# First cross-attention: the copy of the values into their block layout moved from VectorE to ScalarE

**Trace summary.** One profiled execution on the slowest core, in us unless ns is written; L12 is line 12 of the kernel. 1 busy time (PEld: TensorE's weight loads), 2 busy tenths in 40 slices (PEclk: granted clock), 3 DMA queues, 4 the chain that ended last, 5 costly groups with the idle time before them and its releaser, 6 DMA issues. The chain is left out here.

```text
span 2681.7 us, 43771 instructions
## 1 busy us (share of the span) xinstructions
PE 2429.0 (91%) x13232; PEld 1510.9 (56%) x13244; DVE 2192.6 (82%) x3891; ACT 1777.7 (66%) x3501; POOL 1926.2 (72%) x1779
## 2 busy tenths in 40 slices
PE   7969999989979997899999999999989999998575
PEld 5646666656659984344444444443458787886232
DVE  5979999956645554999999999999867777777897
ACT  7847777753323336788888888887546555564997
POOL 5528999947756666799999999998636666666244
PEclk9978999989989998999999999999999999999656
DMA  5921111001128869455555555555532323322001
GB/s 152 423 107 23 23 23 23 16 12 44 43 65 237 230 188 225 162 208 199 190 202 201 206 186 207 192 215 193 199 84 82 91 83 92 87 83 67 13 25 28
DMA packets 241032, 343.66 MB, mean 128 GB/s; under 512 B 46721, under 2 KB 185494, under 8 KB 219938
## 3 DMA queue, kind: packets, MB, share of 16 engines
q1 hardware_dynamic: 217138, 316.34, 35.8%
q0 software_dynamic: 22080, 23.75, 3.8%
q10 hardware_dynamic: 1584, 0.79, 0.1%
HBM read 243.13 MB, written 98.58 MB: 127 GB/s over the span
## 5 line engine op out<-in xcount | busy, mean ns | idle before, releaser
L1894 POOL TENSOR_TENSOR s_drive<-s_du,s_b_sb 128x1024 f32<-128x1024 f32 x256 | 599.3, 2362 | 44.1 <-DVE s_state_ps L2243 43.9
L2243 DVE TENSOR_TENSOR_SCAN s_state_ps<-s_decay_ps,s_drive 128x512 f32<-128x512 f32 x416 | 485.7, 1213 | 31.6 <-ACT s_decay_ps L2040 18.9
L2040 ACT ACTIVATE s_decay_ps<-s_delta,neg_rate 128x508 f32<-128x508 f32 x512 | 342.2, 684 | 124.4 <-DVE s_state_ps L2243 70.6
L2394 PE MATMUL s_y_ps<-s_read,w_ident 128*128 128x512 f32 x832 | 393.6, 598 | 7.6 <-DVE s_read L2257 7.5
L2394 PEld LDWEIGHTS s_y_ps<-s_read,w_ident 128*128 128x128 f32 x832 | 155.0, 191 | 199.1 <-issue 167.0
L2257 DVE TENSOR_TENSOR s_read<-s_state_ps,s_c_sb 128x512 f32<-128x512 f32 x416 | 263.2, 673 | 0.0
L2696 POOL TENSOR_TENSOR c_share<-c_p,c_norm 128x1232 f32<-128x1232 f32 x64 | 148.1, 2315 | 83.1 <-DVE c_norm L2831 83.1
L1436 POOL DMA_INDIRECT m_y_scratch<-e_y,e_index x142 | 138.9, 978 | 79.5 <-DVE e_index L1472 55.6
L744 ACT ACTIVATE b_pT<-b_turn_ps 77x512 f32<-77x512 f32 x256 | 144.7, 592 | 76.1 <-PE b_turn_ps L876 76.1
L2324 PE MATMUL s_f_ps<-w_c_wvo,s_lotT 128*128 128x512 f32 (+1 forms) x312 | 159.9, 611 | 29.4 <-issue 18.4
L2932 PE MATMUL c_f_ps<-c_ctxT,w_c_wqk 128*128 128x308 f32 x512 | 179.7, 438 | 5.9 <-DMA c_ctxT<-in_ctxT_dram 3.2
(11 more groups left out here) (376 smaller groups left out, 6127.3 us busy)
## 6 DMA issues: line engine op xcount, KB each, us to landing
s_b_sb<-s_bc_scratch SPq DMA_DIRECT2D x64, 1024.0 KB, 5.0
s_c_sb<-s_bc_scratch SPq DMA_DIRECT2D x64, 1024.0 KB, 4.9
c_vp_scratch<-s_stage SPq DMA_DIRECT2D x152, 256.0 KB, 2.4
c_vp<-c_vp_scratch SPq DMA_DIRECT2D x64, 576.0 KB, 4.1
m_rows_scratch<-fill SPq DMA_DIRECT2D x33, 1040.0 KB, 26.9
e_w<-in_m_we_dram SPq DMA_DIRECT2D x71, 384.0 KB
e_xg<-m_rows_scratch SPq DMA_DIRECT2D x71, 130.0 KB, 3.0
x<-m_y_scratch POOLq DMA_DIRECT2D x6, 768.0 KB, 15.4
```

Of the source, the lines that this page charges most:

```text
L1894: nc.gpsimd.tensor_tensor(drive[:, (g * states + n) % drives, :, :], du[:, s, :, :], b_sb[:, n, :].unsqueeze(1).broadcast_to([128, halves, ...
L2040: nc.scalar.activation(decay[:, m, :, 1:], delta[:, s, m, :].rearrange("p (b t) -> p b t", t=T)[:, :, 1:], ACT.Exp, scale=core.neg_rate[:, ...
L2243: nc.vector.tensor_tensor_scan(home[:, h, :], decay[:, h, :, :].rearrange("p b t -> p (b t)"), drive[:, (g * states + n) % drives, h, :], ...
L2394: last = nc.tensor.matmul(y_ps[:, m, :], core.ident[:, :], read[:, r % deep, m, :], start=False, stop=(n == states - 1))
```

**Starting point.**

| | us |
|---|---|
| median of 3 runs | 2678.36 (2677.51 to 2682.99) |
| the profiled execution, its own time | 2683.55 |
| its span in the profile | 2681.7 |

**Reference program.**

```python
def _L0_xattn_ref(q, k, v, attn_bias, attention_mask, Wq, bq, Wk, bk, Wv, bv, Wo, bo):
    ...
    qh = (q @ Wq + bq).reshape(b, n, HEADS, DK).transpose(0, 2, 1, 3)
    kh = (k @ Wk + bk).reshape(b, -1, HEADS, DK).transpose(0, 2, 1, 3)
    vh = (v @ Wv + bv).reshape(b, -1, HEADS, DK).transpose(0, 2, 1, 3)
    scores = jnp.einsum('bhnd,bhmd->bhnm', qh * scale, kh)
    scores = scores + attn_bias[:, None, :, :] + attention_mask[:, None, :, :]
    probs = jax.nn.softmax(scores, axis=-1)
    ctx = jnp.einsum('bhnm,bhmd->bhnd', probs, vh)
    ctx = ctx.transpose(0, 2, 1, 3).reshape(b, n, HEADS * DK)
    return ctx @ Wo + bo
...
x = _layernorm(x + _L0_attn_ref(x, ...), axis=-1)
x = _layernorm(x + _L0_xattn_ref(x, ctx_1024, ctx_1024, fside_BxSxS2_0, mask_BxSxS2_ff0, ...), axis=-1)
x = _layernorm(x + _L0_ffn_ref(x, ...), axis=-1)
```

**Patch.** The copy of the values leaves VectorE's step and enters ScalarE's, as the first operation of the step that follows the projection. It waits until VectorE has read the keys. TensorE's turn of the next x waits, as before, for the copy of the values, and now for the reading of the keys too.

```diff
--- before.py
+++ after.py
@@ -733,6 +733,16 @@
                 nc.scalar.activation(qT[:, s, :], q_ps, ACT.Identity,
                                      bias=core.w["b_bq"][:, 0:1]).then_inc(q_ready.sem, 1)
 
+            def values(i, s):
+                if i == 0:
+                    act.wait_ge(prepared.sem, prepared.at(0, 2))
+                if behind(i, v_slots):
+                    act.wait_ge(mixed.sem, mixed.at(i - v_slots, per))
+                act.wait_ge(k_ready.sem, k_ready.at(i, 1))
+                own = v_own[:, i % v_slots, :].rearrange("p (j r c) -> p j r c", j=per, r=quads)[:, :, :, 0:dk]
+                nc.scalar.activation(own, v_ps.rearrange("p (r j c) -> p j r c", r=quads, j=per),
+                                     ACT.Copy).then_inc(v_ready.sem, 1)
+
             def exp(i, s):
                 act.wait_ge(lowered.sem, lowered.at(i, 1))
                 nc.scalar.activation(p[:, s, :, :], p[:, s, :, :], ACT.Exp).then_inc(exped.sem, 1)
@@ -752,6 +762,8 @@
                                      bias=core.w["b_bv"][:, 0:1]).then_inc(cT_ready.sem, 1)
 
             def step(i, s):
+                if on(i, 4):
+                    values(i + 4, (s + 4) % slots)
                 if on(i, 6):
                     normalise(i + 6, (s + 1) % slots)
                 if on(i, 5):
@@ -784,15 +796,6 @@
                     core.w["b_bk"][:, :], core.w["head_mask"][:, :].unsqueeze(2).broadcast_to([128, per, S2]),
                     ALU.add, ALU.mult).then_inc(k_ready.sem, 1)
 
-            def values(i, s):
-                if i == 0:
-                    dve.wait_ge(prepared.sem, prepared.at(0, 2))
-                if behind(i, v_slots):
-                    dve.wait_ge(mixed.sem, mixed.at(i - v_slots, per))
-                own = v_own[:, i % v_slots, :].rearrange("p (j r c) -> p j r c", j=per, r=quads)[:, :, :, 0:dk]
-                nc.vector.tensor_copy(own, v_ps.rearrange("p (r j c) -> p j r c", r=quads, j=per)
-                                      ).then_inc(v_ready.sem, 1)
-
             def bias_max(i, s):
                 dve.wait_ge(scored.sem, scored.at(i, 1))
                 dve.wait_ge(side_ready.sem, side_ready.at(i, 1))
@@ -829,7 +832,6 @@
                     sums(i + 2, (s + 2) % slots)
                 if on(i, 5):
                     keys(i + 5, s)
-                    values(i + 5, s)
 
             around(dve, step)
             dve.wait_ge(x_steps.sem, x_steps.at(B - 1, 2))
@@ -841,6 +843,7 @@
                 pe.wait_ge(x_normed.sem, x_normed.at(i, 1))
                 if behind(i, 1):
                     pe.wait_ge(v_ready.sem, v_ready.at(i - 1, 1))
+                    pe.wait_ge(k_ready.sem, k_ready.at(i - 1, 1))
                 nc.tensor.transpose(xT_ps, xs[:, s, :], core.ident[:, :]).then_inc(x_turned.sem, 1)
 
             def project(i, s):
```

**Effect.** Slower: a run takes 1.5% more time than it did.

| | before | after |
|---|---|---|
| median, us | 2680.16 (2677.51 to 2682.99, 4 runs) | 2717.93 (2717.06 to 2721.47, 4 runs) |
| ratio | | 1.0146, 95% interval 1.0131 to 1.0161 |
| span of the profiled execution | 2681.7 | 2715.3 |
| start of the first copy of the values | 182.8 | 183.0 |
| start of the last copy of c | 561.9 | 595.6 |

The changed kernel takes 37.8 us more, 1.46%. The last three lines, from the rows of the tiles `b_v_own` and `b_cT`, say where: the phase before the first cross-attention ends when it did, the phases behind it take as long as they did, and the 33.6 us by which the profiled spans differ arise inside the first cross-attention. The profiled execution of the kernel before took 2683.55 us, more than any of its four others, so the two profiled executions lie less far apart than the medians.

A forecast was written before the change was run, and what follows sets the result against it. It took a loop of waits through ScalarE and TensorE, 5.61 us a step, as the bound; 0.65 to 0.8 us more in some 60 steps gives 39 to 48 us, hence 2723 us, range 2708 to 2742.

The forecast's parts named there:

- The mechanism: First cross-attention: TensorE's turn of x must wait for ScalarE's copy of the values, behind c; about a microsecond late each step.
- the sum: First cross-attention: 39 to 48 us more over some 60 steps; a lower clock might add a few us.
- The loop: First cross-attention: one loop through ScalarE and TensorE sets the 5.61 us period: 0.95 to projection, 3.05 to p, 1.61 to c.
- its 0.2 us a step: VectorE's saving vanishes in new idle time; rival: VectorE sets the period, 12 us saved, 2666 us (faster 0.03).
- The turn of x: TensorE's first work of the step: starts near 471.7 in place of 470.73, after ScalarE's copy of the values.
- The projection: TensorE, behind the turns of p: starts at 472.75 to 472.9 in place of 472.09.
- The term that was off: Period of the first cross-attention: the loop grows by 0.65 to 0.8 us a step.
- The steps: First cross-attention: some 60 steps have both the new wait and the turns of p.
- The clock: TensorE, idle about 0.9 us of each step, may be granted a lower clock, adding a few us.

**Why the prediction was right.**

The prediction was 2723 us, between 2708 and 2742, slower with a chance of 0.93; the changed kernel took 2717.93 us, 37.8 us or 1.46% more. The mechanism was the one foretold; the sum came out 5 us high.

**The main cause.** Moving the copy of the values from VectorE to ScalarE, behind the copy of c, makes TensorE wait 0.96 us in each step before it may turn the next x; the turns of p stand behind that in TensorE's order, and the projection behind those. The period of the phase, from one copy of c to the next, grew from 5.61 to 6.21 us in 58 steps, and 58 steps at 0.60 us are 35 us. The two profiled executions differ by 33.6 us, all of it in this phase: the 35 us, less 1.6 us by which the first step was longer before, at a lower granted clock. The medians differ by 37.8 us. The other 4 us are not placed in a step; the phases behind this one, which no edit touches, took between 2115.3 and 2122.5 us in the profiled executions of the six kernels timed here. Three runs show that the place of the copy costs, and not its work as such: with TensorE's turn of x made to wait for the copy of c in the kernel before, and no work moved, the period was 6.08 us, and the 0.13 us from there to 6.21 are the later start of the turn, 0.62 in place of 0.49 us behind the copy of c, as the copy of the values comes between them; with the changed kernel's TensorE doing the turns of p before it waits, 5.94 us; with the copy still on ScalarE but put where ScalarE idles, behind the copy of the queries, 5.61 us, and a time of 1.0007 of the kernel before (0.9995 to 1.0020).

**The loop was read rightly.** The prediction took the period as one loop: copy of c, copy of x's transpose, projection, TensorE's work up to the last turn of p, its copy, the exp, the next c. Cut the period in two, the way from the copy of c to the projection and the way from there to the next c: 0.95 and 4.66 us before, 1.65 and 4.56 after, 1.52 and 4.56 with only the wait for c added, 1.28 and 4.66 with the turns of p before the wait. The second way hardly moves; the first is the one that the edits reach, and the period follows it.

**VectorE did not set the period, though it was the busiest engine.** It was busy for 98.16 of 100 us and had almost no idle time in its rows. The prediction said that its 0.2 us a step would vanish in new idle time. They did: in the changed kernel it was busy for 86.93 of 100 us, and giving it a copy of the values as well, beside ScalarE's, made the step no longer (6.19 us, 2714.45 us in all). With ScalarE's copy put behind that of the queries VectorE had the copy taken off and nothing else was late, and the period stayed at 5.61 us. The Trainium skill, Perfetto Trace Analysis, Identifying the Most-Contended Engine, advises to take the engine with the highest occupancy and to optimise it first. Taken for this phase, that rule points at VectorE. The runs disagree: 0.2 us a step came off it at no gain. The same page's advice under Optimization Strategy, to find the gaps between an engine's slices and the semaphores that they wait for, serves better here: on TensorE it leads from the 0.16 us before the projection to ScalarE's copy of x's transpose, which is in the loop.

**Why there is a wait at all.** The turn of x writes other columns than those that hold the values; both lie in one PSUM bank. The Trainium skill, PSUM — Partial Sum Buffer, PSUM bank collisions raise a hardware error, says that two engines must not be in one bank and the same 32 partitions at the same time, whatever the columns, and asks for semaphores by bank and group of 32 partitions, or more simply by bank. No run here shows a collision; every run keeps that order. What the runs show is its price: whoever reads this bank last decides when TensorE starts its step.

**Sizes.** The turn of x was put at 0.56 us behind the start of the copy of c; it was 0.62. The projection was put 0.65 to 0.8 us later than before; it was 0.70. The term that was off is what followed: the loop was to grow by the same amount, but it grew by 0.60, since the way from the projection to the next c became 0.10 us shorter. The steps were put at some 60 and were 58. With both, the 39 to 48 us of the sum become 35. The pair of matmuls that opens the projection showed 0.49 us when TensorE had waited for x's transpose, and 0.39 when it ran on from the turns of p.

**The clock.** The prediction allowed a few us for a lower clock, as TensorE would idle more. That did not happen: from 300 to 500 us the granted clock was 1.00 before and after, with TensorE busy 97 and 85 us of 100. Between 200 and 220 us it was 0.62 before and 0.79 after, so in these two executions it came back to 1.00 earlier in the changed kernel.

**What to carry to other kernels.**

When every engine of a pipeline looks nearly full, follow the loop of waits through one period and check that its parts add up to it; here, work taken off an engine outside that loop was worth nothing, though that engine was busy for 98 of 100 us. Before a reading of a PSUM bank moves to another engine, look at where in that engine's order it will come and at what stands in order behind the next write into that bank: the moved copy cost 0.27 us of ScalarE's time, and the wait that it made cost 0.60 us a step. Where the copy must move, put it where its new engine waits already, or let the waiting engine do its independent work first.

**What the runs showed of the hardware that had not been expected.**

With TensorE's turn of x made to wait for the copy of c in the kernel before, it idled for 0.84 us in each step, and the granted clock from 300 to 500 us was still 1.00. At the start of the phase, where the clock was 0.50 in every profiled execution, the return to 1.00 came at different times: at about 215 us in the kernel before, some 6 us earlier in the changed kernel, and only at about 235 us in this one, where two steps took 10.0 us in place of 6.08 and the later return cost some 7.6 us. Up to then TensorE had been busy for 4.4 to 5.0 of each 5 us. The changed kernel had the longer wait and the earlier return. What sets the time of the return was not settled: each kernel was profiled once, and executions of one kernel differ too, from 2706.74 us at a mean granted clock of 0.947 to 2717.13 us at 0.937.

ScalarE's copy of x's transpose had a median of 262 ns before and 278 ns in the changed kernel, 277 with only the wait for the copy of c added. What makes the difference stays open.
